# Layer 2's last part: one unit of maxima beside each of the first 22 steps, and other steps for the rows of maxima

### What is the reference?

```
xn = _layernorm(x)
q, k = rotary(xn @ Wq.T), rotary(xn @ Wk.T)          # 16 heads of 8
scores = einsum('bhqd,bhkd->bhqk', q, k) * 8 ** -0.5
scores = where(causal, -inf, scores)
attn = softmax(scores, axis=-1)                       # needs each row's maximum
out  = einsum('bhqk,bhkd->bhqd', attn, v)
x = x + out @ Wo.T + _L1_ffn_ref(xn, ...)
```

### What does the change do?

Step i of the drain carried a unit of maxima unless i % 3 = 2, up to step 31; now each of steps 0 to 21 carries one. The rows of maxima of the four quads of the last sequence are transposed at steps 10, 18, 22 and 34 where it was 12, 19, 27 and 34. On VectorE the addition of sequence 12's attention output and the reciprocals for sequence 13 stand behind maxima 17 and 19 of the drain where it was 11 and 13.

```
         def maxima_left(i):
 
-            p = M_LEFT + (2 * i + 2) // 3
-            return p if i % 3 != 2 and p < 4 * UN * NSEQ else None
+            return M_LEFT + i if M_LEFT + i < 4 * UN * NSEQ else None
...
-        ROWS_AT = (12, 19, 27, 34)
+        ROWS_AT = (10, 18, 22, 34)
...
                     if p == 1:
                         reciprocals(LAST.back(3))
-                    if p == 11:
+                    if p == 17:
                         add_output(LAST.back(3), X)
-                    if p == 13:
+                    if p == 19:
                         reciprocals(LAST.back(2))
```

### What did one profiled run look like?

How to read it: one execution, slowest core, us unless ns; L and a number is a source line. 1 busy time by engine, 2 the same in 40 slices (tenths; PEclk the granted TensorE clock), 3 DMA queues, 4 the chain that set the end, 5 groups by cost and what they waited for, 6 DMA issues and landing times.

```text
span 1166.5 us, 24903 instructions
## 1 busy us (share of the span) xinstructions
PE 1071.1 (92%) x9936; PEld 614.8 (53%) x9936; DVE 781.5 (67%) x1615; ACT 612.7 (53%) x853; POOL 489.8 (42%) x476
## 2 busy tenths in 40 slices
PE   6999999999996676999999999999999999999883
PEld 3566666566564333545545545545555555555341
DVE  5787787887874476666667677676676676665540
ACT  3454554554551111665665666565665665655682
POOL 2453443543533063363373373470652652642110
PEclk9999999999998778999999999998999999999997
DMA  5000000000000422433533534533534434435122
GB/s 200 19 10 10 19 10 10 19 10 10 1 1 15 91 51 69 100 103 86 128 113 95 128 104 105 128 87 92 132 89 116 127 91 118 119 98 111 60 69 75
DMA packets 83391, 88.07 MB, mean 75 GB/s; under 512 B 11546, under 2 KB 65835, under 8 KB 83147
## 3 DMA queue, kind: packets, MB, share of 16 engines
q1 hardware_dynamic: 63978, 56.56, 21.4%
q10 hardware_dynamic: 19296, 29.91, 7.7%
HBM read 42.86 MB, written 34.41 MB: 66 GB/s over the span
## 4 chain that ended last, share of the span: by engine, by line
PE 47%; DMA 8%; DVE 6%; issue 2%; POOL 2%; ACT 2%; ACTq 1%; SPq 1%; POOLq 0%; DVEq 0%
PE l_AVB L1338 11%; PE l_MB L1274 8%; PE l_TB L1321 4%; PE l_X L1436 4%; PE l_GB L1388 4%; DMA head_rows<-l_avs 4%; PE l_MB L1292 3%; PE l_TB L1292 3%; DVE l_negmax L1527 2%; DVE l_negmax L1529 2%; DMA qk_parts<-l_parts 1%; PE l_GB L1359 1%; PE l_GB L1361 1%; PE l_X L1379 1%; DMA l_K<-qk_parts 1%
## 5 line engine op out<-in xcount | busy, mean ns | idle before, releaser
L1152 ACT ACTIVATE l_E<-l_TB 128x1024 f32<-128x1024 f32 x297 | 304.0, 1024 | 236.5 <-PE l_TB L1292 236.5
L1527 DVE TENSOR_REDUCE l_negmax<-l_MB 128x2 f32<-128x1024 f32 x124 | 151.7, 1223 | 113.4 <-PE l_MB L1292 112.9
L1529 DVE TENSOR_REDUCE l_negmax<-l_MB 128x2 f32<-128x768 f32 x124 | 118.7, 957 | 84.1 <-PE l_MB L1292 84.1
L1274 PE MATMUL l_MB<-l_K,l_Q 48*128 48x512 bf16 x992 | 123.5, 307 | 40.1 <-DMA l_K<-qk_parts 16.0
L1338 PE MATMUL l_AVB<-l_E,l_V 128*16 128x512 f32 (+3 forms) x2048 | 154.7, 436 | 1.8 <-ACT l_E L1152 1.7
L1274 PEld LDWEIGHTS l_MB<-l_K,l_Q 48*128 48x128 bf16 x992 | 33.7, 94 | 170.4 <-issue 47.8
L1053 POOL TENSOR_SCALAR l_mparts<-l_negmax 128x64 bf16<-128x64 f32 x15 | 5.8, 389 | 278.2 <-DVE l_negmax L1532 278.2
L1321 PE MATMUL l_TB<-l_Q,l_K 51*128 51x256 bf16 (+3 forms) x950 | 114.3, 297 | 0.8 <-ACT l_E L1152 0.8
L1532 DVE TENSOR_REDUCE l_negmax<-l_MB 128x4 f32<-128x1024 f32 x62 | 75.8, 1223 | 36.2 <-PE l_MB L1292 36.2
L1292 PE MATMUL l_MB<-l_mask_qk,l_identb 64*128 64x128 bf16 x620 | 94.5, 230 | 0.0
L226 POOL TENSOR_TENSOR l_rh<-l_rw,l_rr 128x512 f32<-128x512 f32 x64 | 80.7, 1273 | 30.6 <-DVE l_rw L622 30.6
(11 more groups left out here) (196 smaller groups left out, 2261.3 us busy)
## 6 DMA issues: line engine op xcount, KB each, us to landing
head_rows<-l_avs ACTq DMA_DIRECT2D x64, 256.0 KB, 2.5
qk_parts<-l_parts SPq DMA_DIRECT2D x32, 384.0 KB, 4.0
l_Q<-qk_parts SPq DMA_DIRECT2D x192, 64.0 KB
l_K<-qk_parts SPq DMA_DIRECT2D x192, 64.0 KB
l_rope<-l_rope SPq DMA_DIRECT2D x64, 128.0 KB, 2.5
resid<-x SPq DMA_DIRECT2D x16, 256.0 KB, 2.8
l_heads<-head_rows ACTq DMA_DIRECT2D x16, 256.0 KB, 3.9
l_normed<-recip_rows ACTq DMA_DIRECT2D x16, 256.0 KB, 3.4
```

The source lines that it names most:

```text
L1152: nc.scalar.activation(E[:, buf, 1024 * n:1024 * n + 1024], banks[:, :, :].rearrange("p b c -> p (b c)"), ACT.Exp, scale=SCALE).then_inc(e ...
L1274: pe.matmul(banks[:, h % 2, lo:lo + w], Q[rows, m.par, g, qt * P:w], K[rows, m.par, g, 0:w], start=i < 2, stop=False, skip_group_check=True)
L1527: last = red(negmax[:, m.par, 3, h:h + 2], banks[:, :, :], AX.X, ALU.max, negate=True)
L1529: red(negmax[:, m.par, 2, h:h + 2], banks[:, :, 0:384], AX.X, ALU.max, negate=True)
```

### What were the times without the change?

| | |
|---|---|
| median of 3 runs | 1162.57 us |
| lowest, highest | 1162.13, 1168.66 us |
| the profiled execution's own time | 1168.35 us |
| its span in the trace | 1166.5 us |
| busy: PE, DVE, ACT, POOL | 1071.1, 781.5, 612.7, 489.8 us |
| mean granted TensorE clock | 0.964 |

### What happened to the run time?

Change in run time: +0.58%.

The changed kernel takes 1169.41 us in the median of 20 runs (1162.58 to 1177.3), the kernel before 1162.12 us in 20 runs (1158.01 to 1172.77). The ratio is 1.0058, 95% interval [1.0038, 1.0078]: slower, by 0.58% of 1162, or 6.7 us (4.4 to 9.1).

What follows compares the result with a forecast made beforehand. The single PSUM bank pair for maxima was to bound steps 0 to 21: 40.9 + 1.1 + 0.9 = 42.9 us against 36.0; with 28.2 against 30.9 us afterwards, net loss 4.2 us, giving 1167 us, range 1162 to 1172.

Steps and rivals of the forecast that it cites:

- The loop: Drain steps 0 to 21: writing then reducing maxima in one bank pair takes 1.86 us a step, 40.9 us in all.
- The extras: Drain steps 0 to 21: 1.1 us for the output projection, 0.9 us for steps whose values or transposes outlast the reduction.
- The time given back: Drain steps 22 to 46, without maxima: 1.175 us each, 28.2 us where they took 30.9.
- The net: Whole drain: 6.9 us lost before step 22, part regained after it, net loss 4.2 us.
- The rows of maxima sent sooner: Drain: earlier sending shortens no path, as each batch already goes some eight to fifteen steps ahead of use.
- The other side: Drain: clock dip to 0.86 goes, later steps run at 1.02 us, kernel 1161 us; faster by over 1%: 0.03.

### Why the prediction came out right, and what its sum left out

The main cause of the loss is the turn-taking of TensorE and VectorE at the one pair of PSUM banks for maxima. A unit can be written only when the one before has been reduced, which gives a loop of 1.80 to 1.95 us. With a unit beside each of the first 22 steps nearly all of these steps are bound by it. They took 45.0 us where they took 36.0, and TensorE's wait for the reduction rose from 3.3 to 9.3 us. Of the 9.0 us about 1.5 are one more dip of TensorE's clock (two against one, an estimate), the rest is seven more units at the pace of the loop. Two runs show the cause: with the reductions over half their columns steps 0 to 22 took 35.9 us instead of 45.0 and the whole kernel 0.9967 of the time before [0.9934, 1.0000]; with two pairs of banks for maxima in turn, and all work kept, they took 41.3 us, and TensorE no longer waited for reductions. That second run carries less: its ratio, 1.0034 [1.0001, 1.0068], overlaps that of the changed kernel.

- The loop: 22 steps at 1.86 us, 40.9 us, was forecast from the spacing of two neighbouring units in the kernel before. That held: the changed kernel shows the same spacings.
- The extras: 1.1 us for the output projection and 0.9 for long steps were added, 42.9 us in all. Without dips of the clock the steps would take about 42.0 us, so the extras were 0.9 us too large. That estimate comes from a run in which the scores' matmuls were issued three times in nine of the steps: no dip fell into them, and they took 42.5 us, 0.4 of it from the added matmuls.
- The clock: the sum had no term for it, and this is what it left out. TensorE ran at 1.2 GHz twice in these steps, each time after it had waited a good part of the time. The two dips cost 1.5 and 1.4 us against the same steps of the run without them. So the 45.0 us are 2.1 more than forecast, 3.0 for the dips less the 0.9 of the extras.
- The time given back: 28.2 us were forecast for steps 22 to 46, now without maxima, from steps of 1.175 us; they took 27.8, and the gain was 2.8 us against 2.7 forecast.
- The net: 4.2 us were forecast, 6.2 measured in the traces and 6.7 by the ratio. The time forecast was 1167 us, and its range of 1162 to 1172 holds the measured 1169.41. The way and the mechanism were right; the size was 2.0 to 2.5 us short, mostly for want of the clock.
- The rows of maxima sent sooner were forecast to shorten no path. With them back at their old steps the ratio was 1.004 [1.0006, 1.0075], and steps 0 to 46 took 73.8 us against 72.8, a difference no larger than the one more dip of the clock that its trace has.
- The other side was put thus: the dip of the clock behind the wait for the earlier sequence's row of maxima goes, since units fill that time, the later steps run at ScalarE's 1.02 us, and the kernel gains. The opposite happened. The wait for that DMA (0.5 us) did go, but more waits for reductions took its place (14 against 5), and there were two dips (three with the rows of maxima late) where there had been one. The later steps took 1.16 us each (27.8 us for 24).

The Trainium skill, "TensorE: Matmul & The Clock Gate", section "What's actually happening", says that "the default state is throttled, and activity releases the throttle". The traces agree in part. Two 2 us stretches with TensorE busy for only 0.78 and 0.92 us (1074 and 1094 us, below) stand right ahead of the two dips of the changed kernel. But two stretches in a row with 0.95 and 0.93 us (the last three lines) had no dip behind them, so a look at the busy time doesn't foretell a dip.

```profile
1074.00:1076.00 2.00, 0.78 (x12) 0.46 (x12) 1.80 (x3) 1.22 (x2) 1.24 (x4) 1.00 0.00 0
1076.00:1078.00 2.00, 1.65 (x16) 0.95 (x16) 1.13 (x2) 0.65 (x2) 0.00 (x0) 0.58 0.04 8
...
1094.00:1096.00 2.00, 0.92 (x16) 0.40 (x12) 1.42 (x2) 1.82 (x3) 0.73 (x4) 1.00 0.00 0
1096.00:1098.00 2.00, 1.13 (x12) 0.58 (x12) 1.14 (x2) 1.05 (x2) 0.14 (x1) 0.70 0.35 137
1098.00:1100.00 2.00, 2.00 (x15) 0.17 (x12) 0.91 (x1) 1.02 (x1) 0.00 (x0) 0.50 0.00 0
...
1104.60:1106.60 2.00, 0.95 (x16) 0.66 (x16) 1.34 (x2) 1.08 (x2) 0.00 (x0) 1.00 0.00 0
1106.60:1108.60 2.00, 0.93 (x14) 0.51 (x16) 1.43 (x2) 1.69 (x3) 0.87 (x4) 1.00 0.14 54
1108.60:1110.60 2.00, 2.00 (x30) 0.80 (x28) 1.60 (x2) 1.02 (x1) 0.00 (x0) 1.00 0.52 168
```

What stays open is when a dip comes, and how often from execution to execution. There is one profile of each kernel. The drain has one dip before the change and two after it. It has three with the rows of maxima at their old steps, none with the halved reductions, one with two pairs of banks and one with the added matmuls. No timed comparison isolates the dips.

### What carries over to other kernels?

Before work is packed more densely beside a pipeline, find the loop that the packed unit itself runs in (write a buffer, drain it, write again) and take its period from the tightest spacing in the trace: with one buffer no step that holds the unit can be shorter, and steps without it are where the pipeline catches up. Here leaving every third step free kept TensorE's wait for VectorE's reductions at 3.3 us instead of 9.3. If the loop has to go, a second buffer helps little where it is taken from another loop of nearly the same period: here the pace went from 1.86 us a unit to 1.68 us, that of scores and exponential, and the steps took 41.3 us against 45.0, with about 1.4 of the 3.7 us gained owed to a dip fewer (an estimate).

### What did the runs show of the hardware?

A dip of TensorE's clock to 1.2 GHz cost about the same in a stretch where the engine waits for VectorE in nearly every step as in one where it has little room: 1.5 and 1.4 us for the two dips of the changed kernel, step by step against a kernel without them, and 1.5 us for one among the last steps (3.66 against 2.13 us for two steps). With the rows of maxima at their old steps the stretch had three dips and took 46.0 us, 4.0 more than the 42.0 estimated for it without any. Adding matmuls that nobody needs, where TensorE waited anyway, made the stretch in which they ran 2.5 us shorter, in the one profile that there is; but a dip came later, and from the first step to the last exponential only 0.4 us were left of the gain (72.3 against 72.8 us).
